# X projection between two dt replicates, first expert layers in other slots, stacks by quarters, first Silu by halves

**Profiler page.** How to read it: one execution, slowest core, us unless ns; L and a number is a source line. 1 busy time by engine, 2 the same in 40 slices (tenths; PEclk the granted TensorE clock), 3 DMA queues, 4 the chain that set the end, 5 groups by cost and what they waited for, 6 DMA issues and landing times. The chain is left out here.

```text
span 901.4 us, 8646 instructions
## 1 busy us (share of the span) xinstructions
PE 725.8 (81%) x2360; PEld 321.9 (36%) x2360; DVE 678.4 (75%) x1264; ACT 501.5 (56%) x954; POOL 436.1 (48%) x410
## 2 busy tenths in 40 slices
PE   1863877797889887988799887988799779867866
PEld 1321333243334442344334342444334333422432
DVE  1433786888969886998679896889599967999642
ACT  1337455646666557756575656756676557534322
POOL 0010345754647454754566454845466555756300
PEclk9976888789889998998899998999899889968968
DMA  4304201220035003420333004500233021202002
GB/s 145 107 1 121 77 1 59 66 76 0 22 131 153 2 0 112 135 60 0 100 96 110 0 1 130 154 23 0 96 116 83 0 95 40 66 0 95 12 1 105
DMA packets 32977, 58.41 MB, mean 65 GB/s; under 512 B 6080, under 2 KB 15520, under 8 KB 32928
## 3 DMA queue, kind: packets, MB, share of 16 engines
q1 hardware_dynamic: 31776, 56.15, 21.0%
q10 hardware_dynamic: 1152, 1.70, 0.6%
HBM read 38.70 MB, written 2.36 MB: 46 GB/s over the span
## 5 line engine op out<-in xcount | busy, mean ns | idle before, releaser
L1286 POOL TENSOR_TENSOR pS<-hS,Crep 128x512 f32<-128x512 f32 x256 | 327.4, 1280 | 314.3 <-DVE hS L990 313.7
L990 DVE TENSOR_TENSOR_SCAN hS<-aS,pU 128x512 f32<-128x512 f32 x256 | 309.7, 1210 | 0.0
L982 DVE TENSOR_TENSOR pU<-pU,Brep 128x512 f32<-128x512 f32 x256 | 176.4, 689 | 57.7 <-PE pU L448 56.6
L690 ACT ACTIVATE aS<-pA,a_neg 128x512 f32<-128x512 f32 x256 | 174.1, 680 | 63.8 <-PE pA L439 62.5
L448 PE MATMUL pU<-stk,rep_sel 128*128 128x512 f32 x256 | 166.4, 650 | 53.4 <-DVE hS L990 38.4
L439 PE MATMUL pA<-stk,rep_sel 128*128 128x512 f32 x256 | 116.4, 455 | 57.2 <-ACT aS L690 56.1
L733 ACT ACTIVATE hid<-tS 128x512 f32<-128x512 f32 x126 | 79.3, 630 | 112.0 <-DVE tS L1093 106.7
L418 PE MATMUL pAcc<-hid,w2T 128*128 128x512 f32 x252 | 133.2, 611 | 0.5 <-ACT hid L733 0.5
L448 PEld LDWEIGHTS pU<-stk,rep_sel 128*128 128x128 f32 x256 | 52.5, 205 | 152.9 <-DVE hS L990 89.3
L439 PEld LDWEIGHTS pA<-stk,rep_sel 128*128 128x128 f32 x256 | 53.5, 209 | 102.0 <-ACT aS L690 83.4
L456 PE MATMUL pY<-pS,sum_sel 128*32 128x512 f32 x512 | 78.7, 691 | 0.7 <-POOL pS L1286 0.7
(11 more groups left out here) (227 smaller groups left out, 907.4 us busy)
## 6 DMA issues: line engine op xcount, KB each, us to landing
wbc<-w_dram SPq DMA_DIRECT2D x64, 512.0 KB, 4.8
stk<-lo SPq DMA_DIRECT2D x64, 128.0 KB, 2.4
stk<-hi_dt SPq DMA_DIRECT2D x32, 128.0 KB, 2.6
stk<-hi_du SPq DMA_DIRECT2D x32, 128.0 KB, 2.3
x_in<-in_x SPq DMA_DIRECT2D x8, 256.0 KB, 6.6
out<-x SPq DMA_DIRECT2D x7, 256.0 KB, 2.3
w1T<-in_w1T ACTq DMA_DIRECT2D x2, 256.0 KB, 4.6
w2T<-in_w2T ACTq DMA_DIRECT2D x2, 256.0 KB, 13.4
```

Source lines behind the costliest of these rows:

```text
L690: act.activation(aS[k % 4][:], pA[:], ACT.Exp, scale=a_neg[:, k:k + 1]).then_inc(dA_ok, 1)
L982: dve.tensor_tensor(pU[g % 3][:], pU[g % 3][:], Brep[p][:], ALU.mult).then_inc(b_ok, 1)
L990: dve.tensor_tensor_scan(hS[k % 4][:], aS[k % 4][:], pU[g % 3][:], 0.0, ALU.mult, ALU.add).then_inc(h_ok, 1)
L1286: pool.tensor_tensor(pS[k % 8][:], hS[k % 4][:], Crep[p][:], ALU.mult).then_inc(p_ok, 1)
```

**Old kernel.**

| what | us |
| --- | --- |
| median of 3 | 903.5 (903.05 to 903.8) |
| profiled execution / its span | 903.16 / 901.4 |
| TensorE busy | 725.8 (81%) |
| VectorE busy | 678.4 (75%) |
| ScalarE busy | 501.5 (56%) |
| GpSimd busy | 436.1 (48%) |
| first scan starts | 91.21 |
| last scan's chain piece starts | 845.70 |

**Computes.**

```python
x = x + 0.5 * ffn(layernorm(x))
x = x + attn(layernorm(x))
x = x + 0.5 * ffn(layernorm(x))

def attn(x):                                   # 128 features, 256 inner, 16 states
    xb, z = split(rmsnorm(x, norm_w) @ in_proj_w.T)
    u = silu(causal_conv4(xb) + conv_b)
    dt_low, B, C = split(u @ x_proj_w.T)       # 16 + 16 + 16: the "X projection"
    dt = softplus(dt_low @ dt_proj_w.T + dt_proj_b)
    h_t = exp(dt_t * A) * h_{t-1} + (dt_t * u_t) * B_t
    y = (sum_n h * C + u * D) * silu(z)
    return rmsnorm(y @ out_proj_w.T + x, norm_f_w)

def ffn(x):                                    # 8 experts, top 2, and a shared one
    we = top2_weights(x @ gate_w.T + lb_bias)
    return sum_e we[e] * relu(x @ w1[e])**2 @ w2[e] + relu(x @ cfc)**2 @ cproj
```

**Change tried.** In each batch: TensorE does the X projection in slot 21, ahead of the dt replicate of tile 23 (which stood in slot 20) and behind the dtu replicate of tile 23; ScalarE reads it in slot 19. The shared expert of "x" becomes the first of the nine and its first layer moves into the last slot of the iteration before; all others move up one slot. The second half's last two convolution taps go to slot 16, the z projection to slot 17, the B and C projections to slots 26 and 28. The stacks are sent q = 0 first for dt and dtu, with a semaphore for each quarter.

In the prologue the normalisation `xm` goes from ScalarE and GpSimd to VectorE, the first Silu is done for each half behind its own convolution, with the table loaded ahead of both, and the read of the weight rows goes behind the first softplus. In the epilogue three first layers stand ahead of the weight rows instead of six, and five plus one behind them; a seventh bank takes one more.

```diff
-        X_FIN, X_STACK = 10, 2
-        X_E = (0, 1, 2, 3, 4, 5, 6, 7, 8)
-        X_D = (1, 2, 3, 4, 5, 6, 7, 8, 9)
+        X_T, X_FIN, X_STACK = 9, 9, 2
+        X_U = (NT - 1, 0, 1, 2, 3, 4, 5, 6, 7)
+        X_D = (0, 1, 2, 3, 4, 5, 6, 7, 8)
-        Y_TAP = ((14, 14, 14, 14), (15, 15, 15, 15))
-        Y_Z, Y_SILU, Y_XP = (16, 16), 18, 20
-        Y_DT, Y_EX, Y_LG, Y_TM, Y_HI = (21, 24), (21, 25), (22, 26), (23, 28), (24, 29)
+        Y_TAP = ((14, 14, 14, 14), (15, 15, 16, 16))
+        Y_Z, Y_SILU, Y_XP = (17, 17), 18, 21
+        Y_DT, Y_EX, Y_LG, Y_TM, Y_HI = (21, 24), (21, 25), (22, 27), (23, 28), (24, 29)
-        Y_B, Y_C = 27, 30
+        Y_B, Y_C = 26, 28
...
+            def stack_part(h, i, q):
+                part = slice(64 * q, 64 * q + 64)
+                sp.dma_start(stk[i][h][0:64, q, :].bitcast(F32), hi[h][i][part].bitcast(F32)).then_inc(stk_ok[h][i][q], 16)
+                sp.dma_start(stk[i][h][64:P, q, :].bitcast(F32), lo[h][i][part, :].bitcast(F32)).then_inc(stk_ok[h][i][q], 16)
+
             def stack(h, m):
...
+                sp.wait_ge(lo_ok, m * 4 + 2 * h + 1)
+                stack_part(h, 0, 0)
+                sp.wait_ge(lo_ok, m * 4 + 2 * h + 2)
+                stack_part(h, 1, 0)
+                stack_part(h, 0, 1)
+                stack_part(h, 1, 1)
...
+            def ordered_up(m, j, p):
+                if j == 0:
+                    pe.wait_ge(xnT_ok["x"], m + 1)
+                    pe.wait_ge(C_ok, m)
+                elif j == 1:
+                    pe.wait_ge(relu_ok["x"], m + 1)
+                else:
+                    pe.wait_ge(t_ok["x"], m * E + j - 1)
+                pe.matmul(bank["x"][:], w1T[:, first_order[j], :], xnT["x"][p][:], start=True, stop=True).then_inc(full["x"], 1)
...
+                    if k == Y_XP and "x" in parts:
+                        project((silu_ok, n + 2), [xpT[:, h, :] for h in range(HV)], [u_[1 - p][h] for h in range(HV)])
+                    if k == Y_XP:
+                        replicate_dt(n, k + A_AHEAD - 1)
+                    elif k == Y_XP - 1:
+                        pass
+                    elif k + A_AHEAD < NT:
                         replicate_dt(n, k + A_AHEAD)
...
                     side_slot(k, n, p, parts)
+                    if k == Y_XP:
+                        replicate_dt(n, k + A_AHEAD)
+                    if k == X_U[0] and n < NB - 2:
+                        ordered_up(n + 2, 0, p)
...
-                    if k == Y_XP:
+                    if k == Y_XP - 2:
                         act.wait_ge(full["x"], use_x(m, UY_DTL) + 1)
                         act.activation(dbl[:], bank["x"][0:XR, :], ACT.Copy).then_inc(dbl_ok, 1)
...
-                for j in range(len(up_bank)):
+                for j in range(UP_EARLY):
                     last_up(j)
                 side_slot(W_SWT, N_LAST, 0, ("w",))
+                for j in range(UP_EARLY, len(last_bank)):
+                    last_up(j)
                 last_down(0)
-                last_up(len(up_bank))
-                for j in range(1, E + 1):
+                last_up(len(last_bank))
+                last_down(1)
+                last_up(len(last_bank) + 1)
+                for j in range(2, E + 1):
                     last_down(j)
...
+                act.preload_act_table_set("silu_and_others")
                 for h in range(HV):
                     act.wait_ge(conv_full[h], 1)
                     act.activation(xz[:, h, :], first_conv[h][:], ACT.Identity, bias=conv_b[:, h:h + 1]).then_inc(xz_ok, 1)
-                act.wait_ge(xz_ok, HV)
-                act.activation(uz[0][:, 0:HV, :], xz[:, 0:HV, :], ACT.Silu).then_inc(half["silu"], 1)
+                    act.wait_ge(xz_ok, h + 1)
+                    act.activation(uz[0][:, h, :], xz[:, h, :], ACT.Silu).then_inc(half["silu"], 1)
...
-                gate_slots(-1, 1, range(TOP_SQRT + 1, NT))
                 first_abs(0)
                 softplus_exp(0, 0)
                 softplus_log(0, 0)
+                gate_slots(-1, 1, range(TOP_SQRT + 1, NT))
```

More of the change, by code:

```diff
@@ L153, in build_program @@
         up_bank = (bank["x"], pU[0], pU[1], pU[2], pA, pY)
+        last_bank = up_bank + (bank["w"],)
         UP_EARLY = 3
@@ L203, in build_program @@
         dt_ok = sem("dt"); dtu_ok = sem("dtu")
-        hid_du_ok = sem("hi_du"); lo_ok = sem("lo"); stk_ok = [[sem(f"stk{h}{i}") for i in range(2)] for h in range(HV)]
+        hid_du_ok = sem("hi_du"); lo_ok = sem("lo"); stk_ok = [[[sem(f"stk{h}{i}{q}") for q in range(2)] for i in range(2)] for h in range(HV)]
         dtrep_ok = sem("dtrep"); durep_ok = sem("durep"); dA_ok = sem("dA"); b_ok = sem("b"); h_ok = sem("h")
         p_ok = sem("p"); ysum_ok = sem("ysum"); yd_ok = sem("yd"); yg_ok = [sem(f"yg{h}") for h in range(HV)]
-        nb_ok = {c: sem(f"nb_{c}") for c in ("w", "x", "y")}; s_ok = sem("s"); rr_ok = sem("rr"); ms_ok = sem("ms"); lms_ok = sem("lms"); rms_ok = sem("rms")
+        nb_ok = {c: sem(f"nb_{c}") for c in ("w", "x", "y")}; s_ok = sem("s"); nby_ok = sem("nby"); rr_ok = sem("rr"); ms_ok = sem("ms"); lms_ok = sem("lms"); rms_ok = sem("rms")
         nrm_ok = sem("nrm"); x2_ok = sem("x2")
@@ L248, in build_program @@
         W_D = (23, 24, 25, 26, 27, 28, 29, 30, 31)
-        G_LN, G_NORM, G_T, G_GATE, G_BIAS = 3, 5, 7, 8, 9
+        G_LN, G_NB, G_NORM, G_T, G_GATE, G_BIAS = 3, 4, 5, 7, 8, 9
         GATE, W_BIAS, TOP, TOP_SQRT, TOP_END = 11, 12, 13, 16, 17
@@ L419, in expert_down, with ordered_down @@
                 last.then_inc(hid_used[c], 1)
+            def ordered_up(m, j, p):
[7 more added lines that the diff above has]
+                pe.matmul(bank["x"][:], w1T[:, first_order[j], :], xnT["x"][p][:], start=True, stop=True).then_inc(full["x"], 1)
+            def ordered_down(m, j):
+                pe.wait_ge(hid_ok["x"], m * (E + 1) + j + 1)
+                last = pe.matmul(pAcc[:], w2T[:, first_order[j], :], hid[j % 2][:], start=(j == 0), stop=(j == E))
+                last.then_inc(hid_used["x"], 1)
             def project(read, lhs, rhs):
@@ L433, in replicate_dt @@
                 h, s, q = selected(k)
-                if k % (RG * CG) == 0:
-                    pe.wait_ge(stk_ok[h][0], n * 64 + 64)
+                if k % (RG * CG) == 0 or k % (RG * CG) == 2:
+                    pe.wait_ge(stk_ok[h][0][q], n * 32 + 32)
                 g = n * NT + k
@@ L442, in replicate_dtu @@
                 h, s, q = selected(k)
-                if k % (RG * CG) == 0:
-                    pe.wait_ge(stk_ok[h][1], n * 64 + 64)
+                if k % (RG * CG) == 0 or k % (RG * CG) == 2:
+                    pe.wait_ge(stk_ok[h][1][q], n * 32 + 32)
                 g = n * NT + k
@@ L462, in side_slot @@
                 if "x" in parts:
[L463 to L473, removed]
+                    for j in range(1, E + 1):
+                        if k == X_U[j]:
+                            ordered_up(m, j, 1 - p)
+                    for j in range(E + 1):
+                        if k == X_D[j]:
+                            ordered_down(m, j)
+                    if k == X_T:
                         pe.wait_ge(oT_ok["x"], m + 1)
-                        untranspose("x", (relu_ok["x"], m + 1), oT)
+                        untranspose("x", (t_ok["x"], m * E + E), oT)
                 if "w" in parts:
@@ L543, in side_slot @@
                             pe.matmul(conv_bank[h][:], inzT[:, h * P:(h + 1) * P], xmT[:], start=True, stop=True).then_inc(zfull_ok, 1)
-                    if k == Y_XP:
-                        project((silu_ok, m + 1), [xpT[:, h, :] for h in range(HV)], [u_[1 - p][h] for h in range(HV)])
                     for h in range(HV):
@@ L555, in last_up @@
             def last_up(j):
-                if j == len(up_bank):
+                if j == len(last_bank) - 1:
+                    pe.wait_ge(swT_ok, N_LAST + 3)
+                if j == len(last_bank):
                     pe.wait_ge(relu_ok["w"], M_LAST + 1)
-                elif j > len(up_bank):
-                    pe.wait_ge(t_ok["w"], M_LAST * E + j - len(up_bank))
-                pe.matmul(up_bank[j % len(up_bank)][:], w1T[:, first_order[j], :], xnT["w"][0][:], start=True, stop=True).then_inc(full["w"], 1)
+                elif j > len(last_bank):
+                    pe.wait_ge(t_ok["w"], M_LAST * E + j - len(last_bank))
+                pe.matmul(last_bank[j % len(last_bank)][:], w1T[:, first_order[j], :], xnT["w"][0][:], start=True, stop=True).then_inc(full["w"], 1)
             def last_down(j):
@@ L571, in epilogue @@
                     side_slot(k, N_LAST, 0, ("w",))
-                for j in range(len(up_bank)):
+                for j in range(UP_EARLY):
                     last_up(j)
                 side_slot(W_SWT, N_LAST, 0, ("w",))
+                for j in range(UP_EARLY, len(last_bank)):
+                    last_up(j)
                 last_down(0)
-                last_up(len(up_bank))
```

(75 more changed lines are left out.)

**After the run.** Change in run time: -1.4%.

The changed kernel takes 891.33 us (median of 4, 887.69 to 894.76) against 903.64 us before: ratio 0.9857, 95% interval 0.9815 to 0.9899. It is 12.3 us faster where 23.6 were forecast. The profiled execution took 892.94 us.

A forecast was written before the change was run, and what follows sets the result against it. VectorE's scans were taken to set the middle's pace. Projection 15, taps and shared expert 3, prologue 3 and epilogue 4 made 25 us; as neighbouring waits absorb some, 880 us was forecast, range 869 to 892.

The forecast's parts named there:

- The X projection: Middle batches: projection starts 2.6 us sooner, when Silu ends; 1.3 to 3 us per batch, 2.2 likely, 15 us over seven.
- The shift of the expert layers: Middle batches: starting the shared expert a slot earlier, with split second-convolution taps, shaves some waits; 3 us in all, an estimate.
- The forecast's way to a slower kernel, 907 us: Batches: delayed dt replicate starves exponentials by over 2.6 us, boundary first-layer work stalls ScalarE; 907 us, chance of slower 0.05.
- The prologue: Before the first scan: fewer stack transfers awaited, Silu by halves, normalisation on VectorE, less broadcast competition; sum 3 us.
- The first two: Prologue: four stack quarters needed instead of eight, 2.4 us; Silu by halves with early table load and VectorE normalisation, perhaps 2.
- The third: Prologue: the later broadcast competes with the stacks and costs about 1 us.
- The epilogue: Kernel's end: weight transposes no longer wait behind first layers, 2.4 us; busier TensorE and one product less afterwards, 2; sum 4.

**Why the forecast came out twice too large.**

The main cause of the measured outcome: moving the X projection between two dt replicates wins 22 us, and moving the transposes behind the first expert layers (the layers x) into slot 9, as part of the shift of these layers by one slot, takes 14 us back. With the projection moved alone the kernel took 881.5 us (before: 903.5); with the transposes alone put back from slot 9 to slot 10 the changed kernel took 877.4 instead of 891.3. That the measured time lies inside the forecast's range of 869 to 892 us, at its edge, is luck: one term was far too small and another had the wrong sign.

**The X projection: right mechanism, the term was too small.** The forecast said that the projection would start when Silu ends, 2.6 us sooner, that part of VectorE's wait (5.5 us) would move behind it, and that 1.3 to 3 us, likely 2.2, would stay in each of seven batches, 15 us. It starts 0.06 us after Silu, the wait does move (the one for the expert layer behind it grows from 2.06 to 5.00 us), and 2.1 us stay there. But alone the move shortens a middle batch by 3.4 us, 99.0 to 95.6. 1.5 us of it were in tiles 7 and 10, half a batch away, at a mean clock of 0.95 over the batch instead of 0.93. In tile 7, 0.95 us, it is the granted clock: over a first layer there it was 0.50 before and 1.00 with the projection moved, and the layer's two passes took 1.02 us for 1.91. Why tile 10 became shorter is not shown. The forecast took the passes at half clock as given and counted nothing for a clock that changes elsewhere in the batch.

**The shift of the expert layers: the wrong sign.** The forecast had the earlier shared expert and the split convolution taps "shave some waits: 3 us in all". In the changed kernel the shift costs 13 us (878.2 without it, 891.3 with it), and the cause is one slot: VectorE's read of the transposes moved to slot 9, where TensorE first sums the states of four tiles, and VectorE, which works its program in order, holds the next scan behind it. The interval between scans 9 and 10 is 4.92 us with the transposes in slot 9 and 1.80 in slot 10, where the one behind it is 0.3 us longer. Nothing wanted the result earlier: the statistics that read it stayed in slot 10. On the Trainium skill's page "PSUM — Partial Sum Buffer", section "Engine vs sequencer instructions", ScalarE's, VectorE's and GpSimd's queues are strict FIFOs; the trace agrees, with 2.41 us in which VectorE waits for the input of this read, while the input of its next product had been written before the wait began. The shift alone, in the kernel before, makes it 12 us slower (915.0 against 903.0), and there the loss is another: the batch's first two intervals grow by 1.9 us, as VectorE waits 2.01 us for a first layer, not 0.97, while tiles 9 and 10 together are no longer than before. The forecast's way to a slower kernel, 907 us, had a stall at this boundary, but of ScalarE. No run put the transposes back in this kernel, so what slot 9 costs there stays open.

**What the clock adds.** In the changed kernel, with the sum of the states at 1.07 us VectorE waits 0.92 us in slot 9 and the batch takes 96.7; with the sum at 1.93 us it waits 2.41 and the batch takes 99.0. Of the 2.4 us between the two batches 1.5 are in slot 9. The granted clock over the sum is 1.00 in the one case, which is 2.4 GHz, and 0.50, 1.2 GHz, in the other. The page "TensorE: Matmul & The Clock Gate" of the Trainium skill, Part 1, lists 1.2 and 2.4 GHz as the two states of the array's clock gate; the trace agrees, with sums that take 1.8 times as long at the lower one. Why the clock falls in one batch and not in the next of the same program no run here settles, nor whether the spread of the changed kernel's times, 887.7 to 894.8, comes from it.

**The rest of the shift, the taps, and the z, B and C projections: nothing in sum.** With the transposes in slot 10 a batch of the changed kernel takes 95.55 us, with the projection's move alone 95.60. What these moves win in tiles 7, 10 and 16 they give back in tiles 0, 1, 18 and 27. The moves of the taps and of the z, B and C projections were not run by themselves.

**The prologue: the step that failed was the transfer.** The forecast counted 2.4 us for waiting for four stack transfers instead of eight, 2 for Silu and normalisation, and 1 lost to the broadcast that competes with the stacks. The first two came in part: from the start of the first batch's statistics, which takes out the loads' different arrival, the transfer needed last was issued 3.2 us earlier (32.6 us for 35.7). The third was too small: the weight rows, read later, put 1 MB of broadcasts right ahead of the stacks, and the time from the last needed issue to the first replicate went from 2.5 us to 6.8 to 8.1 in the three kernels with this prologue and its late weight rows. By the same count the first scan comes after 41.2 to 43.0 us in these three, after 40.4 to 41.1 in four kernels with the old prologue, and after 39.0 with the weight rows read early. Over the whole time the early read changed nothing beyond the spread (890.7 against 891.3). On the Trainium skill's page "DMA: Bandwidth & Descriptors", section "Issuing engines are not separate DMA queues", DMAs started by different engines share 16 DMA engines and interleave; the trace agrees, with stacks that take a median of 7.8 us to land right behind the broadcasts and 3.5 with the broadcasts issued earlier.

**The epilogue: right, 4 us forecast.** The forecast had the weight rows no longer wait 2.4 us behind first layers, and the down products gain 2 us. Alone the epilogue is worth 3.2 to 3.5 us (900.0 against 903.5): the weight rows no longer wait 2.4 us, and the first two passes of the down products behind the broadcast take 1.65 us, not 2.08. In the changed kernel's own profile it is 7.3, of which 1.6 are an out projection that the change does not touch (2.02 us for 3.62). Against the kernel with the projection's move alone, whose out projection takes 2.02 us too, it is 6.0 (from the last scan to the end 53.3 us there, 47.3 in the changed kernel). So its worth hangs in part on the clock that the down products meet.

The sum, by the single runs: -22.0 for the projection, +13.9 for slot 9, -3.5 for the epilogue, -11.6 us without the late first scan; measured -12.3. With the transposes in slot 10 the changed kernel is 25.6 us faster than the kernel before, about what the projection and the epilogue give by themselves. The forecast's own sum, 15 + 3 + 3 + 4, missed on its first term by 7 us too little and on the second by 17 too much.

**What to carry to other kernels.**

In a program of slots a piece of side work that nobody needs earlier isn't free to move up: look at what the two engines do first in the new slot, since the consumer in an in-order engine holds all that stands behind it. When a change has several parts, time the best-founded part alone; here it beat the whole by 10 us. And moving small transfers ahead in time did not help here while large ones were moved into the same stretch.

**What was not expected of the hardware.**

The same eight passes of the state sum take 1.07 or 1.93 us in batches of one program, the changed kernel, at a granted clock of 1.00 or 0.50, and a batch with them 96.7 or 99.0 us. Moving the X projection alone cut TensorE's idle time ahead of it from 4.65 to 1.86 us; the mean clock of the whole batch rose from 0.93 to 0.95, and two tiles half a batch away became 1.5 us shorter. The shorter idle time by itself does not settle the clock: the changed kernel has the same 1.86 us there, and 0.91 over the batch.

Middle batches also come in few lengths. They take 99.0 us in the kernel before, with the new epilogue alone and in the whole change, and 95.3 to 95.6 in the three fastest kernels (the projection moved alone, the whole change without the shift, and with the transposes in slot 10), though the intervals inside them differ by up to 3 us. So what one part is worth can come as a step of the whole batch, and not as the sum of the waits that it removes; why, no run here shows.
